# Low halves of probabilities in another order, and scale and bias of Q on ScalarE instead of VectorE

## The edit

It does four things. SyncE sends the low half of tile 1's probabilities to be transposed right behind the high half, and no longer behind the first transposes of layer 1's normalised rows. VectorE makes that low half behind the variance of x1, and no longer ahead of Q half 0 and the last form. It makes the low half of tile 0 ahead of the max and subtraction of tile 1 (with `add_form` 3 and 4 at other places). Scale and bias of Q go from one VectorE instruction per half (128x768) to three ScalarE instructions (128x256) per half, in steps 2 to 30.

```diff
@@ SyncE
                     transpose_blocks(pt1[1][0], e1[0], pt1_hi_landed[1])
+                    after_held(sp, transposes_held, p1_lo_made, 2 * p + 2)
+                    after_held(sp, transposes_held, sum1_ready, 2 * p + 2)
+                    transpose_blocks(pt1[1][1], e1[1], pt1_lo_landed[1])
                 if mid:
 ...
                     transpose_rows(1, 0, ht1_hi, j)
-                if last:
-                    after_held(sp, transposes_held, p1_lo_made, 2 * p + 2)
-                    after_held(sp, transposes_held, sum1_ready, 2 * p + 2)
-                    transpose_blocks(pt1[1][1], e1[1], pt1_lo_landed[1])
                 if mid:
                     transpose_rows(1, 1, ht1_lo, j)
@@ VectorE
-                if last:
+                if last and not carried:
                     p1_low(1, p)
-                if now:
+                if now and not seven(i):
                     dve.wait_ge(q_psum, 2 * i + 1)
                     biased_columns(0, q_pair(i, 0), qt, bq_col, col(w_undo, WQ), q_ready)
                 if carried:
                     add_form(j, 6)
                     dve.wait_ge(x1_ready, f_before(j) + f_parts(j))
                     variance(1, x1, j)
+                    p1_low(1, p)
 ...
-                if now:
+                if now and not seven(i):
                     dve.wait_ge(q_psum, 2 * i + 2)
                     biased_columns(1, q_pair(i, 1), qt, bq_col, col(w_undo, WQ), q_ready)
 ...
                     leak_and_mask(0, lambda: add_form(i, 2))
+                    add_form(i, 3)
                     low_sums(0, 3)
-                    shift1(0, lambda: add_form(i, 3))
-                    add_form(i, 4)
+                    shift1(0, lambda: add_form(i, 4))
                     leak_and_mask(1, lambda: add_form(i, 5))
                     low_sums(3, 4)
+                    p1_low(0, j)
                     shift1(1)
-                    p1_low(0, j)
                     sum_and_invert(0, j)
@@ ScalarE
+                def query(half):
+                    act.wait_ge(q_psum, 2 * i + half + 1)
+                    for c in range(3):
+                        k = 3 * half + c
+                        ins = nc.scalar.activation(qt[:, k, :], q_pair(i, half)[:, c * 2 * P:(c + 1) * 2 * P], ACT.Identity,
+                                                   bias=bq_col[:, k:k + 1], scale=w_undo[:, WQ:WQ + 1])
+                    ins.then_inc(q_ready, 1)
                 if last:
                     p1_high(1, p)
+                if now and seven(i):
+                    query(0)
                 if mid:
                     act.wait_ge(shift_ready[1], j + 1)
                     act.wait_ge(ht_landed[0], LANDED * i)
                     normalise(1, x1)
+                if now and seven(i):
+                    query(1)
```

## The computation

```python
# layer 0
h = jnp.maximum(_layernorm(x), 0.0)
q = _heads(h @ Wq + bq); k = _heads(h @ Wk + bk); v = _heads(h @ Wv + bv)
probs = softmax(q @ k.T / np.sqrt(HEAD_SIZE) + bias)      # bias: 0 on edges, -9e15 elsewhere
x = x + (probs @ v) @ Wf + bf
# layer 1
h = jnp.maximum(_layernorm(x), 0.0)
hv = einsum('bnd,ade->bane', h, W); th = tanh(hv)
attn = leaky(th @ w_src + (th @ w_dst).T, 0.2)
attn = softmax(where(adj, attn, -999.0))
out = elu(attn @ hv + b)
gate = sigmoid(h @ H_w.T + H_b)
x = x + gate * out + (1.0 - gate) * h
```

## Baseline

| | |
|---|---|
| time, median of 3 runs | 2726.34 us (2725.95 to 2729.07) |
| the profiled execution, its own time | 2724.92 us |
| its span, first to last instruction | 2723.1 us |
| mean granted TensorE clock | 0.961 |
| TensorE matmul busy | 2499.8 us, 92% |
| VectorE busy | 2142.5 us, 79% |
| ScalarE busy | 994.9 us, 37% |
| GpSimd busy | 785.0 us, 29% |
| DMA queue 1, share of 16 engines | 48.7% |
| chain that ended last | PE 59%, DVE 16%, DMA 8%, issue 7%, SyncE's queue 6%, ACT 2% |

### One profiled run, no edit

The page is one execution under the profiler, slowest core; times in us unless marked ns, Lnnn a source line. Parts: engine busy times, 40 slices in busy tenths (PEclk is TensorE's granted clock), DMA queues, the critical chain, the costliest instruction groups (busy, mean ns, idle before and its releaser), DMA issues.

```text
span 2723.1 us, 56736 instructions
## 1 busy us (share of the span) xinstructions
PE 2499.8 (92%) x22691; PEld 1777.9 (65%) x22691; DVE 2142.5 (79%) x3100; ACT 994.9 (37%) x1295; POOL 785.0 (29%) x562
## 2 busy tenths in 40 slices
PE   7999999999999999999999999999999999999997
PEld 5666666666666666666666666666666666666665
DVE  7877877778877788777787777887777877778868
ACT  6433333333333233333333333433323333333334
POOL 1232233222331332322223312233222232222322
PEclk9999999999999999999999999999999999999999
DMA  7464545454554544454444545354554545444442
GB/s 239 122 141 103 128 119 127 110 120 103 130 116 123 126 95 127 112 130 120 100 123 127 119 120 124 92 130 113 128 121 99 128 115 130 114 111 112 127 105 48
DMA packets 603273, 325.09 MB, mean 119 GB/s; under 512 B 515808, under 2 KB 532704, under 8 KB 603232
## 3 DMA queue, kind: packets, MB, share of 16 engines
q1 hardware_dynamic: 603232, 324.50, 48.7%
HBM read 172.60 MB, written 29.88 MB: 74 GB/s over the span
## 4 chain that ended last, share of the span: by engine, by line
PE 59%; DVE 16%; DMA 8%; issue 7%; SPq 6%; ACT 2%; DVEq 0%; POOL 0%; ACTq 0%; POOLq 0%
PE pair_prj L752 40%; PE pair_prj L776 8%; PE pair_prj L1030 5%; DMA p_place<-arena 4%; DMA arena<-arena 4%; SPq L590 3%; SPq L596 3%; PE pair_att L792 2%; DVE p_place L1553 2%; DVE bn_out L1213 2%; DVE max L1577 2%; PE pair_att L875 2%; DVE arena L1492 2%; ACT h_hi L1875 1%; DVE arena L1257 1%
## 5 line engine op out<-in xcount | busy, mean ns | idle before, releaser
L752 PE MATMUL pair_prj<-w_hi,arena 128*128 128x512 f16 (+1 forms) x4776 | 1121.0, 325 | 3.6 <-DVE arena L1448 2.1
L752 PE MATMUL pair_prj<-w_lo,arena 128*128 128x512 f16 (+1 forms) x2388 | 776.7, 325 | 0.0
L752 PEld LDWEIGHTS pair_prj<-w_hi,arena 128*128 128x128 f16 x4776 | 467.4, 98 | 309.5 <-DVE arena L1448 2.4
L776 PE MATMUL pair_prj<-arena,w_hi 128*128 128x256 f16 x2376 | 428.7, 287 | 3.1 <-DVE arena L1257 2.3
L2242 POOL TENSOR_TENSOR rstd<-var_eps,minus_half 128x2 f32<-128x2 f32 x62 | 62.2, 1002 | 1044.5 <-DVE var_eps L1226 1037.5
L776 PE MATMUL pair_att<-arena,w_hi 128*128 128x256 f16 x2160 | 356.9, 273 | 0.0
L776 PE MATMUL pair_prj<-arena,w_lo 128*128 128x256 f16 x1188 | 339.6, 286 | 0.0
L752 PEld LDWEIGHTS pair_prj<-w_lo,arena 128*128 128x128 f16 x2388 | 233.9, 98 | 148.1 <-issue 0.7
L776 PE MATMUL pair_att<-arena,w_lo 128*128 128x256 f16 x1080 | 294.4, 273 | 0.0
L776 PEld LDWEIGHTS pair_prj<-arena,w_hi 128*128 128x128 f16 x2376 | 240.6, 103 | 41.8 <-DVE arena L1257 2.9
L1875 ACT ACTIVATE h_hi<-arena,shift,rstd 128x768 f16<-128x768 f32 x124 | 120.6, 1019 | 382.0 <-DVE shift L1231 382.0
(11 more groups left out here) (244 smaller groups left out, 4363.7 us busy)
## 6 DMA issues: line engine op xcount, KB each, us to landing
w_hi<-forms SPq DMA_DIRECT2D x179, 288.0 KB, 4.3
w_lo<-forms SPq DMA_DIRECT2D x179, 288.0 KB, 4.8
arena<-in_x SPq DMA_DIRECT2D x63, 768.0 KB, 4.3
out<-arena SPq DMA_DIRECT2D x64, 384.0 KB, 2.3
arena<-arena SPq DMA_TRANSPOSE x372, 3.3
arena<-in_L_gnn_Wq SPq DMA_DIRECT2D x2, 1152.0 KB, 7.8
arena<-in_L_gnn_Wk SPq DMA_DIRECT2D x2, 1152.0 KB, 11.8
w_hi<-in_L_gnn_Wv SPq DMA_DIRECT2D x2, 1152.0 KB, 12.3
```

The lines of the kernel that those rows point to most:

```text
L752: mm = nc.tensor.matmul(pair[:, lo:hi], lhs(a, k), weight(m, k, b)[:, lo:hi], start=(k == 0 and n == 0), stop=(k == KT - 1 and n == 2))
L776: mm = nc.tensor.matmul(pair[:, c * 256:(c + 1) * 256], weight(m, k, a)[:, o:o + P], (ht0_hi, ht0_lo)[b][:, k, :], start=(k == 0 and n == ...
```

## A guess before measuring

TensorE was taken to bound the kernel; removing 30 x 7.3 = 219 us gave 2507 us, and some 5 us for small new waits made 2512 us, within 2490 to 2575; faster 0.94, same 0.03, slower 0.03.

## Timing with the edit

New time over old: 0.9558, so faster.

| | before | after |
|---|---|---|
| time, median | 2727.38 us (4 runs) | 2607.52 us (4 runs) |
| ratio, 95% interval | | 0.9558 (0.954 to 0.9577) |
| the profiled execution, its own time | 2724.92 us | 2608.01 us |
| its span | 2723.1 us | 2606.2 us |
| mean granted TensorE clock | 0.961 | 0.988 |

The change made the kernel 4.4% faster, about 120 us; 2512 us was forecast, 2490 to 2575 as the range. One of the four runs after (3165.38 us, granted clock 0.753) is left out of the ratio.

A forecast was written before the change was run, and what follows sets the result against it.

The forecast's parts named there:

- The wait and the low clock behind it would go: On TensorE at `attend(1)` and K half 1: 7.3 us a group saved, 30 x 7.3 = 219 us in all.
- Q half 1 on ScalarE, behind the normalisation, would be in time: ScalarE's second Q half, 1.2 us, ends near 1432; if after 1441, about 2735 us; chance of slower 0.03.
- I allow some 5 us for small new waits (forms still loading, values evacuated just in time): Allowance over the whole kernel for new waits, some 5 us, taking the forecast from 2507 to 2512 us.
- VectorE's load as such: VectorE's work itself, or its slowing beside GpSimd, sets the pace; taking Q away gave the gain; no chance given.
- The place of V's low half: Only that VectorE instruction's place is at fault; moved earlier, the wait goes, 2500 to 2540 us; no chance given.
- Loading forms: Form loads by DMA took the gain back; with GpSimd's bias first, 2590 us or more; no chance given.

## Review

### Why the prediction was right in its main step and wrong in its sum

The main cause of the measured gain is the new order of the transposes and of the low halves that feed them. TensorE had waited 30 times, 169.0 us in all, for the transposed low half of the second tile's probabilities; after the change that wait is gone. With the new orders alone, Q left on VectorE, the kernel took 2576.3 us against 2727.1 before; with Q on ScalarE alone, the orders left, 2682.9. Added to the new orders, Q on ScalarE cost 31 us. What each of the three altered places in the order gives by itself was not tried.

**The wait and the low clock behind it would go: right.** The prediction priced one group at 7.3 us: 5.86 us of standing still, and 0.86 and 0.59 us for work at a lower clock behind it. After the change the attention of the second tile takes 1.21 us instead of 2.08 and the next K projection 5.88 instead of 6.54, both at full granted clock.

**Q half 1 on ScalarE, behind the normalisation, would be in time: right, but it was only asked of TensorE.** The three instructions of a half took 1.45 us where 1.2 was estimated. TensorE's attention of the second tile never waited for Q. What the prediction didn't ask is what stands behind those 1.45 us in ScalarE's own order: there the h of the first output tile is made again, GpSimd adds it ahead of the output bias, and VectorE's minimum waits for that bias. The minimum began 10.02 us after the shift of the normalisation instead of 8.75.

**"I allow some 5 us for small new waits (forms still loading, values evacuated just in time)": wrong, and this is the step that failed.** This term had to hold the low half of layer 0's V, whose PSUM place TensorE writes next, and that wait alone measured 63.9 us, 28 times up to 2.3 us. Behind 14 of the 28 the granted clock over the next 6.57 us was 0.74 or 0.75, which costs 1.7 us a time, 24 us in all: 88 us, against the 5 allowed for everything. The prediction gave all 7.3 us to each group without asking whether VectorE could follow. Before the change the low half of V was out about 0.5 us before TensorE wrote its place. Counted from the first output form that VectorE adds in a group, it is out after 56.93 us instead of 61.25 in one group of each kernel: 4.3 us earlier, where TensorE could have come 7.3 us earlier. 7.3 - 4.3 - 0.5 leaves 2.5 us, and the wait measured 2.28. This is a rough sum: averaged over 28 groups it is 56.7 instead of 61.8 us, 5.1 us earlier, which leaves 1.7.

The cause of VectorE's delay is shown, not only argued, by how far the end of that minimum lies behind the shift. In each kernel it is the same within 0.02 us in all 28 groups:

| kernel | end of the minimum after the shift | time |
|---|---|---|
| before | 9.31 us | 2727.1 us |
| Q on ScalarE alone, the orders left | 10.56 us | 2682.9 us |
| whole change | 10.58 us | 2607.5 us |
| GpSimd adds the bias ahead of h | 9.99 us | 2590.7 us |
| new orders alone, Q on VectorE | 9.32 us | 2576.3 us |
| Q half 1 one place later on ScalarE | 9.23 us | 2562.3 us |

Against the whole change, 28 groups times what each of the last three gained there gives 17, 35 and 38 us; measured were 17, 31 and 45 us. That they come so close is in part luck, since the gain arrives by two ways: shorter waits and a higher clock. The waits for V's low half and for the next result of the chain, the low half of layer 1's values, fell by 2, 9 and 20 us together. The low clock followed 7, 1 and none of the stops instead of 14, which at 1.71 us each gives back 12, 22 and 24 us. The sums are 14, 31 and 44 us. The first two rows don't compare in time, since the wait for transposed probabilities led there.

None of the rivals explains the whole. VectorE's load as such is not what the change relieved: with Q back on VectorE, which made it busy for 2190.2 us instead of 2135.9, the kernel was 31 us faster. The place of V's low half is not at fault alone: with that instruction ahead of the softmax sums the wait moved to the next result of the chain, 106.5 us in all, and the time rose to 2661.9 us. Loading forms cost 14.5 us of waits after, against 5.9 before: 8.6 us more, in the order of the allowance. In the best run, 2562.3 us against 2512 forecast, TensorE still waits 33.9 us for V's low half and 21.7 us for the low half of layer 1's values. Ahead of the latter, VectorE takes two low halves of normalised rows beside GpSimd's additions, 5.06 us in the best run and in the whole change, where the same two took 3.44 us before. That slowing is longer than the wait of up to 0.8 us behind it; what the kernel would gain without it was not tried.

### What to carry to other kernels

A wait that goes gives back its time only as far as the second latest result allows: before multiplying the wait by its count, look at everything else the waiting engine depends on in the same period, buffers that must be freed included, and note how long before use it is ready; here it was 0.5 us behind a wait of 5.9. Work moved to an idle engine still delays what stands behind it in that engine's order, so follow that order to its consumers, two engines on, and not only to the consumer of the moved work. What one group shows, of the clock above all, is counted over the groups before it is multiplied: here the low clock followed only half of the stops. Where two parts of a change act on the same stretch, time each alone: here one part gave 151 us alone, the other 44, and both together 120.

### What the runs showed of the hardware

- Behind stops of TensorE at the same place in the loop, the granted clock fell the more often the longer the stop: behind 14 of 28 stops of 2.28 us, 7 of 28 of about 1.97 us, and none of 28 of 1.21 us. Where it fell, it was 0.74 or 0.75 on average over the next 6.57 us. In one of these groups it was still 1.00 for the first 1.2 us after TensorE had started again, then 0.50 (1410.4 to 1413.7), and 1.00 again while TensorE worked on; a pair of 512-column matmuls goes from 0.59 us to 1.06 us and back. The Trainium skill, "TensorE: Matmul & The Clock Gate", section "What's actually happening", says that the clock gate has two levels, 1.2 and 2.4 GHz, and that activity releases the lower one; the trace agrees, with granted clocks of 0.50 and 1.00 and the 1.06 and 0.59 us.
- VectorE's minimum over 128x768 float32 in SBUF took 2.15 us instead of 0.56 when GpSimd's addition (1368.93 to 1370.74) had just begun, and ended at 1371.16, 0.42 us behind it. The Trainium skill, "SBUF — State Buffer", section "SBUF: two separate sides", describes the port pair of these two engines as a lock held for a whole instruction, with the other engine blocked and not slowed. The trace agrees: the extra 1.59 us is about the 1.73 us that the addition still had to run.
